# Weight loads from ScalarE's queue with the small ones first, and one weight's parts made per step of the filling

## The chip, the cores and the metric

The kernel runs on one core of a Trainium2 chip. Its time is the device time of one execution in microseconds (us); three executions give a median. Lower is better.

## What is computed

A batch of 128 graphs of 128 nodes with 384 features goes through two pre-norm attention layers, each added to its input. Cut to what matters:

```python
def L0(f, adj):                        # 12 heads of 32, additive attention, gated
    h  = einsum('bnd,ade->bane', f, W)
    th = tanh(h)
    a  = leaky(th @ w_src + swap(th @ w_dst), 0.2)
    a  = softmax(where(adj, a, -999))
    o  = elu(einsum('banm,bame->bane', a, h) + b)
    g  = sigmoid(f @ H_w.T + H_b)
    return g * o + (1 - g) * f

def L1(f, adj):                        # 6 heads of 64, dot-product attention
    q, k, v = f @ Wq + bq, f @ Wk + bk, f @ Wv + bv
    p = softmax(q @ k.T / 8 + where(adj, 0, -9e15))
    return (p @ v) @ Wf + bf

x = x + L0(relu(layernorm(x)), adj)
x = x + L1(relu(layernorm(x)), adj)
```

All tensors are float32; the six weights W, H_w.T, Wq, Wk, Wv, Wf are 384 x 384.

## The kernel before

One graph is a block: its 128 nodes lie on the 128 partitions. The kernel is a software pipeline written out by hand, with one program for each engine. Each program runs `body(t)` for t from 0 to 136 (`STEPS = NB + 9`), and in a step each instruction group works on the block `g = t - k` of its own stage k. The order of groups in a `body` is fixed in the code; engines meet only through semaphores, one for each named result (`after(eng, name, g)` waits until block g's result is there). ScalarE's steps are numbered one or two lower than VectorE's for the same work. The names are those of the trace without buffer numbers: `h0` and `h1` are the normalized inputs of the two layers, `h0T` and `h1T` their transposes (made by transposing DMAs from SyncE's queue), `th` the tanh, `lk` the first layer's scores, `p0m`, `p0n` its probabilities, `rows_d` a scattered copy of the destination terms, `z` the sum of both terms in PSUM, `res` the output.

A float32 matrix is multiplied as two float16 parts: `whi`, the scaled weight rounded, and `wlo`, what is left of it. ScalarE makes the high part (L398, three instructions for a weight, one for each 128 rows), VectorE the low part (L559, three as well, which read the weight and its high part).

Before the pipeline there is a set-up. SyncE issues 16 loads (L224): the six weights, the two attention vectors, and the biases; then the masks (L227) and the inputs (L238). VectorE takes each weight's largest magnitude (L524) and that of the small columns (L519 to L522), from which a scale for each weight is worked out (L528 to L549, with two small matmuls); the scales come when VectorE has run its steps 0 and 1. W_H and W_G (the first layer's two weights) are split at ScalarE's step 1 and VectorE's step 2. The second layer's four weights, W_Q, W_K, W_V and W_F, lie meanwhile in tiles that the pipeline needs later: W_Q in `lk`, W_K in `x1`, W_V in `p1`, W_F in `qkT`. They are split all together: by ScalarE before its step 2 (L491), by VectorE before its step 4 (L717). VectorE then adds to the output bias what the value bias gives (L722), and GpSimd splits gate bias and output bias into three bfloat16 parts each (L333 to L338), before its steps 3 and 6. TensorE waits for all low parts before its step 7 (L853).

In the steps that matter, ScalarE's order is: cast of `p0m` (L404), eight exponentials (L407), `h1` (L412), `th` (L417), `sdT` (L426), `p0n` (L430), `h0` (L445), gate (L450), `h0n` (L458), the scores (L462, L464), `hp` (L469), four exponentials (L479). VectorE's begins with L566 (reciprocal), L570 (statistics of the input), L574, L580 (`hp32`, which waits for `th`), L589 and L594.

## Time and profile before

| | before |
|---|---|
| median of three runs | 1870.3 us |
| the three runs | 1867.23, 1870.30, 1872.84 us |
| profiled execution | 1870.86 us |
| its span | 1868.9 us |
| TensorE busy | 1783.5 us, 95% |
| VectorE busy | 1762.9 us, 94% |
| ScalarE busy | 1758.8 us, 94% |
| GpSimd busy | 1187.4 us, 64% |
| mean granted TensorE clock | 0.992 of full speed |

The span is the time from the first to the last recorded instruction; what lies around it, 2.0 us here, is start and end. Shares are averages over the whole span, of which the first 100 us are set-up and filling and the last 20 draining; three engines are nearly full in between. PE is TensorE, PEld its weight loads, DVE VectorE, ACT ScalarE, POOL GpSimd, and SP or SPq SyncE and its queue.

### The profile page before, as it was taken

The page shows a single profiled execution, that of the slowest core. Times are in us where ns is not written, and L with a number is a line of the kernel's source. Part 1 is how long each engine was busy: PE and PEld are TensorE (multiplying, and loading weights), DVE is VectorE, ACT ScalarE, POOL GpSimd, SP SyncE. Part 2 cuts the span into 40 slices and gives each one's busy share as a digit, 9 for nine tenths or more (in the row PEclk, how much of TensorE's full clock was granted, in tenths as well). Part 3 has the DMA queues.
Part 4 walks back from the last instruction along what each step waited for, and adds up shares of the span by engine and source line. Part 5 has one row for each costly group of instructions (what it writes and reads, how often), then busy time and mean ns, then how long its engine had stood idle before and what let it go on. Part 6 is the DMA issues. An engine that isn't in the chain of part 4 may idle for free.

```text
span 1868.9 us, 55654 instructions
## 1 busy us (share of the span) xinstructions
PE 1783.5 (95%) x22153; PEld 1300.9 (70%) x22153; DVE 1762.9 (94%) x3892; ACT 1758.8 (94%) x4244; POOL 1187.4 (64%) x1594
## 2 busy tenths in 40 slices
PE   2599999999999999999999999999999999999996
PEld 1367777777777777777777777777777777777764
DVE  6899999999999999999999999999999999999984
ACT  3799999999999999999999999999999999999982
POOL 6666666666666666666666666666666666666642
PEclk9899999999999999999999999999999999999998
DMA  4567667677677677776776766766767677667651
GB/s 129 93 118 130 133 127 140 122 130 139 125 130 137 129 131 129 133 134 129 131 133 126 135 132 128 140 124 128 137 128 132 134 131 134 124 130 139 116 116 43
DMA packets 754179, 237.38 MB, mean 127 GB/s; under 512 B 717824, under 2 KB 753152, under 8 KB 753920
## 3 DMA queue, kind: packets, MB, share of 16 engines
q1 hardware_dynamic: 753920, 233.83, 66.5%
q8 instruction: 174, 2.85, 0.6%
q14 instruction: 85, 0.70, 0.1%
HBM read 31.61 MB, written 25.17 MB: 30 GB/s over the span
## 4 chain that ended last, share of the span: by engine, by line
PE 79%; DMA 8%; DVE 8%; ACT 2%; POOL 2%; issue 1%; SPq 1%; POOLq 0%; DVEq 0%
PE ps L738 12%; PE ps L739 11%; PE ps L741 11%; PE ps L752 5%; DMA p0Ta<-p0n 4%; PE ps L766 4%; PE ps L772 4%; PE ps L811 3%; PE ps L817 3%; PE ps L814 3%; PE ps L730 3%; PE ps L731 3%; PE ps L732 3%; PE ps L792 3%; PE ps L789 3%; PE ps L786 3%
## 5 line engine op out<-in xcount | busy, mean ns | idle before, releaser
L367 POOL TENSOR_TENSOR eh<-fexp,hq 128x384 f32<-128x384 f32 x128 | 128.1, 1001 | 352.1 <-DVE fexp L598 352.1
L407 ACT ACTIVATE lk<-lk,mx 128x128 f32<-128x128 f32 x1024 | 313.9, 390 | 0.1
L738 PE MATMUL ps<-whi,h0T 128*128 128x384 f16 x768 | 253.1, 330 | 14.4 <-DMA h0T<-h0n 9.2
L739 PE MATMUL ps<-wlo,h0T 128*128 128x384 f16 x768 | 252.7, 329 | 0.0
L440 ACT ACTIVATE p<-ps,mx 128x128 f32<-128x128 f32 x768 | 208.8, 367 | 9.9 <-DVE mx L586 9.9
L371 POOL TENSOR_TENSOR h0n<-h,h0n 128x384 f16<-128x384 f32 x128 | 118.2, 923 | 112.1 <-ACT h0n L458 112.1
L378 POOL TENSOR_TENSOR hp<-hp 128x384 f16<-128x384 f32 x128 | 114.2, 893 | 91.8 <-ACT hp L469 91.7
L741 PE MATMUL ps<-whi,h0T 128*128 128x384 f16 x768 | 168.9, 329 | 0.0
L479 ACT ACTIVATE lk<-lk,mx 128x128 f32<-128x128 f32 x512 | 163.9, 405 | 4.2 <-DVE mx L638 4.2
L594 DVE TENSOR_TENSOR p0n<-lk,p0n 128x1024 f16<-128x1024 f32 x128 | 156.0, 1219 | 0.2 <-ACT p0n L430 0.2
L646 DVE TENSOR_REDUCE mx<-lk 128x8 f32<-128x1024 f32 x128 | 154.2, 1205 | 0.1
L352 POOL TENSOR_TENSOR p0m<-lk,p0m 128x512 f16<-128x512 f32 x128 | 148.5, 1160 | 0.4 <-ACT p0m L404 0.3
L464 ACT ACTIVATE lk<-ps,inv 128x1024 f32<-128x1024 f32 x128 | 142.8, 1115 | 0.0
L701 DVE SCALAR_TENSOR_TENSOR qkT<-ps,inv,qkb 128x768 f32<-128x768 f32 x128 | 130.3, 1018 | 10.4 <-PE ps L817 9.3
L363 POOL TENSOR_TENSOR h1n<-h,h1n 128x384 f16<-128x384 f32 x128 | 117.2, 916 | 27.4 <-ACT h1n L422 18.4
L430 ACT CAST p0n<-lk 128x1024 f16<-128x1024 f32 x128 | 134.3, 1050 | 0.0
L586 DVE TENSOR_REDUCE mx<-ps 128x6 f32<-128x768 f32 x128 | 122.6, 958 | 8.0 <-PE ps L752 5.0
L380 POOL TENSOR_TENSOR xh<-xin,hq 128x384 f32<-128x384 f32 x128 | 129.3, 1010 | 0.0
L738 PE MATMUL ps<-whi,h1T 128*128 128x384 f16 x384 | 126.2, 329 | 1.7 <-DMA h1T<-h1n 1.7
L789 PE MATMUL ps<-h1T,wlo 128*128 128x128 f16 x1152 | 127.0, 219 | 0.0
L786 PE MATMUL ps<-h1T,whi 128*128 128x128 f16 x1152 | 127.0, 219 | 0.0
L792 PE MATMUL ps<-h1T,whi 128*128 128x128 f16 x1152 | 127.0, 219 | 0.0
(188 smaller groups left out, 6935.6 us busy)
## 6 DMA issues: line engine op xcount, KB each, us to landing
xin<-in_x SPq DMA_DIRECT2D x128, 192.0 KB, 2.7
out_x<-res SPq DMA_DIRECT2D x128, 192.0 KB, 2.9
adj<-in_adj SPq DMA_DIRECT2D x16, 128.0 KB, 2.7
h0T<-h0n SPq DMA_TRANSPOSE x128, 2.8
rows_d<-sdT SPq DMA_DIRECT2D x128, 6.0 KB
p0Tb<-p0m SPq DMA_TRANSPOSE x128, 3.1
p0Ta<-p0n SPq DMA_TRANSPOSE x128, 4.4
h1T<-h1n SPq DMA_TRANSPOSE x128, 2.8
```

What stands on the lines that cost most here:

```text
L352: nc.gpsimd.tensor_tensor(p0m[:, g % 2, 1], lk[:, g % 3, 2 * AB:A, :], p0m[:, g % 2, 0], ALU.subtract).then_inc(s["p0Tb_lo"], 1)
L407: last = nc.scalar.activation(lk[:, g % 3, h, :], lk[:, g % 3, h, :], ACT.Exp, bias=mx0[:, g % 2, h:h + 1])
L440: last = nc.scalar.activation(p1[:, g % 2, n, m, :], bank(B_S + n)[:, m, :], ACT.Exp, bias=mx1[:, g % 2, n, m:m + 1])
L479: last = nc.scalar.activation(lk[:, g % 3, h, :], lk[:, g % 3, h, :], ACT.Exp, bias=mx0[:, g % 2, h:h + 1])
L594: nc.vector.tensor_tensor(p0n[:, g % 2, 1], lk[:, g % 3, 0:2 * AB, :], p0n[:, g % 2, 0], ALU.subtract).then_inc(s["p0Ta_lo"], 1)
L646: nc.vector.tensor_reduce(mx0[:, g % 2, 0:2 * AB], lk[:, g % 3, 0:2 * AB, :], AX_X, ALU.max, negate=True).then_inc(s["mx0a"], 1)
L738: mm(dst, xT[:, 0, c, :], whi[:, w, c, :], start=(c == 0 and bias is None), stop=False)
L739: mm(dst, xT[:, 0, c, :], wlo[:, w, c, :], start=False, stop=False)
L741: last = mm(dst, xT[:, 1, c, :], whi[:, w, c, :], start=False, stop=(c == KC - 1 and stop))
L786: mm(ps[:, B_QK + 0, m * N:(m + 1) * N], whi[:, W_Q, k, m * P:(m + 1) * P], h1T[:, g % 2, 0, k, :], start=(k == 0), stop=False)
L789: mm(ps[:, B_QK + 0, m * N:(m + 1) * N], wlo[:, W_Q, k, m * P:(m + 1) * P], h1T[:, g % 2, 0, k, :], start=False, stop=False)
L792: last = mm(ps[:, B_QK + 0, m * N:(m + 1) * N], whi[:, W_Q, k, m * P:(m + 1) * P], h1T[:, g % 2, 1, k, :], start=False, stop=(k == KC - 1))
```

## The change

The 16 loads are issued from ScalarE's queue, at the head of its program, instead of from SyncE's, and their order is another: the four small tensors that the maxima need (b, bv and two columns of biases) first, then W, w_dst, w_src, H_w.T, Wq, Wk, Wv, Wf, and last the biases that are used later. SyncE's program now begins with masks and inputs.

The split of the second layer's weights is spread: ScalarE makes the high parts of W_Q, W_K, W_V and W_F before its steps 2, 3, 4 and 5, and VectorE the low parts before its steps 4, 5, 6 and 7. ScalarE's one wait for all low parts before step 4 becomes a wait for those of W_Q before step 4 and for those of W_V before step 6. TensorE waits for W_V's before step 7 and for W_F's before step 9.

The two scratch tiles of the bias split, `split_rest` and `part`, are no longer tensors of their own; they lie in slots 5 and 4 of `x1`. `project` gets a parameter that no call uses. GpSimd's program has the same instructions in the same order.

```diff
-        split_rest = sb("split_rest", [96, D])
-        part = sb("part", [96, D], BF16)
...
-        bfr = res[:, 1, :]
-        hbr, rest = res[:, 0, :], split_rest[:]
+        bfr, split_rest = res[:, 1, :], x1[:, 5, :]
+        part = x1[:, 4, 0:D // 2].bitcast(BF16)
+        hbr, rest = res[:, 0, :], split_rest[0:96]
...
         @block.sync
-            for n, dst, src in (
-                    (6, b0r[:], on_rows(b, P)), (W_H, w32(W_H), W), (7, w_ds[:, 0, :], on_rows(w_dst, P)),
...
-                sp.dma_start(dst, src).then_inc(w_loaded[n], 16)
...
         @block.scalar
+            for n, dst, src in (
+                    (6, b0r[:], on_rows(b, P)), (9, bvc[:], bv), (14, mcol[:, 0, :], Hb_c), (15, mcol[:, 1, :], bf_c),
+                    (W_H, w32(W_H), W), (7, w_ds[:, 0, :], on_rows(w_dst, P)), (8, w_ds[:, 1, :], on_rows(w_src, P)),
+                    (W_G, w32(W_G), HwT), (W_Q, w32(W_Q), Wq), (W_K, w32(W_K), Wk), (W_V, w32(W_V), Wv), (W_F, w32(W_F), Wf),
+                    (10, bfr, on_rows(bf, P)), (11, hbr, on_rows(H_b, P)), (12, qkb[:, 0, :], bq), (13, qkb[:, 1, :], bk)):
+                nc.scalar.dma_start(dst, src).then_inc(w_loaded[n], 16)
...
-                if t == 1 + 1:
-                    for m in (W_Q, W_K, W_V, W_F):
-                        for c in range(KC):
-                            weight(m, c)
+                if 0 <= t - 1 - 1 < 4:
+                    for c in range(KC):
+                        weight((W_Q, W_K, W_V, W_F)[t - 1 - 1], c)
                 if t == 2 + 2:
-                    act.wait_ge(wlo_done, 6 * KC)
+                    act.wait_ge(wlo_done, 3 * KC)
+                if t == 6:
+                    act.wait_ge(wlo_done, 5 * KC)
...
+                if 0 <= t - 4 < 4:
+                    weight((W_Q, W_K, W_V, W_F)[t - 4], t - 4 + 2)
                 if t == 4:
-                    for k, m in enumerate((W_Q, W_K, W_V, W_F)):
-                        weight(m, k + 2)
...
                 if t == 7:
+                    pe.wait_ge(wlo_done, 3 * KC)
+                if t == 7:
+                    pe.wait_ge(wlo_done, 4 * KC)
+                if t == 7:
+                    pe.wait_ge(wlo_done, 5 * KC)
+                if t == 9:
                     pe.wait_ge(wlo_done, 6 * KC)
```

SyncE's queue at its start, before, from the last weight on:

```order
L224 DMA qkT<-in_Wf 128x1152
L224 DMA bvc<-in_bv 128x3
L224 DMA res<-in_bf 128x384
L224 DMA mcol<-in_Hb_c 128x3
L224 DMA mcol<-in_bf_c 128x3
L224 DMA res<-in_H_b 128x384
L224 DMA qkb<-in_bq 128x3
L224 DMA qkb<-in_bk 128x3
L227 DMA adj<-in_adj 128x1024 x2
L238 DMA xin<-in_x 128x384 x3
```

And ScalarE's program at its start, with the change:

```order
L394 DMA b0r<-in_b 128x32
L394 DMA bvc<-in_bv 128x3
L394 DMA mcol<-in_Hb_c 128x3
L394 DMA mcol<-in_bf_c 128x3
L394 DMA lk<-in_W 128x1152
L394 DMA w_ds<-in_w_dst 128x384
L394 DMA w_ds<-in_w_src 128x384
L394 DMA lk<-in_HwT 128x1152
L394 DMA lk<-in_Wq 128x1152
```

The columns `bvc` and `mcol` have moved from behind the last weight to ahead of the first, and masks and inputs (`adj`, `xin`) no longer stand behind any weight.

ScalarE before, where the weights are split (`whi<-lk` is W_Q, `x` W_K, `p` W_V, `qkT` W_F):

```order
L469 CAST hp<-hp 128x12x32
L398 ACTIVATE whi<-lk,scl 128x384 x3
L398 ACTIVATE whi<-x,scl 128x384 x3
L398 ACTIVATE whi<-p,scl 128x384 x3
L398 ACTIVATE whi<-qkT,scl 128x384 x3
L417 ACTIVATE th<-ps,inv 128x384
```

And with the change at the turn from its step 3 to its step 4 (the lines are one lower than before):

```order
L461 ACTIVATE lk<-ps,inv 128x512
L463 ACTIVATE lk<-ps,inv 128x1024
L468 CAST hp<-hp 128x12x32
L478 ACTIVATE lk<-lk,mx 128x128 x4
L397 ACTIVATE whi<-p,scl 128x384 x3
L403 CAST p0m<-lk 128x512
L406 ACTIVATE lk<-lk,mx 128x128 x8
```

Each weight but W_Q now stands between the four exponentials that end a step and the cast and eight exponentials that begin the next.

VectorE before, ahead of its step 4:

```order
L559 SCALAR_TENSOR_TENSOR wlo<-lk,scl,whi 128x384 x3
L559 SCALAR_TENSOR_TENSOR wlo<-x,scl,whi 128x384 x3
L559 SCALAR_TENSOR_TENSOR wlo<-p,scl,whi 128x384 x3
L559 SCALAR_TENSOR_TENSOR wlo<-qkT,scl,whi 128x384 x3
L722 SCALAR_TENSOR_TENSOR res<-res,ps 128x384
```

And with the change from the end of step 4 into step 5:

```order
L686 TENSOR_TENSOR sdn<-sd,sdn 128x2x3x4
L696 TENSOR_SCALAR nmr<-mv,rstd 128x1
L559 SCALAR_TENSOR_TENSOR wlo<-x,scl,whi 128x384 x3
L570 BN_STATS bst<-xin 128x6
L580 SCALAR_TENSOR_TENSOR hp<-ps,fac,b0r 128x384
L589 TENSOR_TENSOR ths<-th,w_ds 128x768
```

W_K's low parts stand at the head of step 5, and those of W_V and W_F in the same way at the heads of steps 6 and 7.

## Rows read from the trace of the kernel before

**Rows 1.** the page's part 4, the chain of the whole span by engine.

```profile
PE 79%; DMA 8%; DVE 8%; ACT 2%; POOL 2%; issue 1%; SPq 1%; POOLq 0%; DVEq 0%
```

**Rows 2.** 100 us stretches: length; busy PE, PEld, DVE, ACT, POOL; clock, DMA share, GB/s.

```profile
1600.00:1700.00 100.00, 100.00 (x1274) 73.95 (x1272) 97.77 (x219) 99.14 (x241) 65.82 (x88) 1.00 0.70 134
...
sum 1700.00, PE 1690.13 PEld 1241.59 DVE 1649.09 ACT 1669.52 POOL 1107.63; mean PE 99.42 PEld 73.03 DVE 97.01 ACT 98.21 POOL 65.15
```

**Rows 3.** the chain piece by piece, filling: start us, us, what.

```profile
64.67 0.66 POOL res L333
...
68.09 0.92 POOL fb L338
...
78.75 2.45 ACT lk L407 x8
...
100.04 0.87 PE ps L766 x6
```

**Rows 4.** VectorE's timeline to 24 us: start us, us, instruction, [idle before <-releaser].

```profile
16.63 0.16 DVE L519 TENSOR_REDUCE wmax<-bvc 128x1 f32<-128x3 f32 x1 [5.07 <-DMA mcol<-in_bf_c]
...
19.96 1.34 DVE L524 TENSOR_REDUCE wmax<-qkT 128x1 f32<-128x1152 f32 x1
...
22.82 0.15 DVE L538 TENSOR_TENSOR wall<-wmax,floors 128x2 f32<-128x2 f32 x1
```

**Rows 5.** DMA issues in the first 20 us: KB each, us from issue to landing.

```profile
qkT<-in_Wf SPq DMA_DIRECT2D x1, 576.0 KB, 9.9
xin<-in_x SPq DMA_DIRECT2D x3, 192.0 KB, 7.5
```

**Rows 6.** the timeline of SyncE's queue (SPq) to 20 us.

```profile
1.18 0.42 SPq L224 DMA_DIRECT2D lk<-in_W  x1
...
4.60 0.48 SPq L224 DMA_DIRECT2D qkT<-in_Wf  x1
...
8.71 2.66 SPq L227 DMA_DIRECT2D adj<-in_adj  x2
```

**Rows 7.** stretches of 1 us, the same columns.

```profile
2.00:3.00 1.00, 0.00 (x0) 0.00 (x0) 0.00 (x0) 0.00 (x1) 0.69 (x3) 1.00 0.46 46
...
11.00:12.00 1.00, 0.00 (x0) 0.00 (x0) 0.56 (x1) 0.00 (x0) 0.86 (x3) 1.00 1.03 424
```

**Rows 8.** GpSimd's timeline in the set-up.

```profile
9.85 8.05 POOL L317 TENSOR_SCALAR_AFFINE_SELECT rows_d<-rows_d 96x512 f16<-96x512 f16 x12
```

**Rows 9.** ScalarE's timeline in the filling.

```profile
39.03 1.63 ACT L398 ACTIVATE whi<-lk,scl 128x384 f16<-128x384 f32 x3
...
43.59 1.62 ACT L398 ACTIVATE whi<-qkT,scl 128x384 f16<-128x384 f32 x3
45.67 0.58 ACT L417 ACTIVATE th<-ps,inv 128x384 f32<-128x384 f32 x1 [0.46 <-PE ps L741]
...
56.81 0.58 ACT L417 ACTIVATE th<-ps,inv 128x384 f32<-128x384 f32 x1 [0.49 <-PE ps L741]
...
74.67 0.69 ACT L462 ACTIVATE lk<-ps,inv 128x512 f32<-128x512 f32 x1 [2.75 <-PE ps L774]
...
78.05 0.62 ACT L404 CAST p0m<-lk 128x512 f16<-128x512 f32 x1
```

**Rows 10.** VectorE's timeline, and L559 on W_K: ns min/median/max.

```profile
49.26 0.95 DVE L589 TENSOR_TENSOR ths<-th,w_ds 128x768 f32<-128x768 f32 x1
...
57.42 0.62 DVE L580 SCALAR_TENSOR_TENSOR hp<-ps,fac,b0r 128x384 f32<-128x384 f32 x1 [1.98 <-ACT th L417]
...
82.31 0.62 DVE L580 SCALAR_TENSOR_TENSOR hp<-ps,fac,b0r 128x384 f32<-128x384 f32 x1 [1.67 <-ACT th L417]
...
L559 DVE SCALAR_TENSOR_TENSOR wlo<-x,scl,whi x3: 606/852/1348, 41.9 to 43.7; 128x384 f16<-128x384 f32 x3
```

**Rows 11.** GpSimd's L371 at 49.30, and all of L371: ns min/median/max.

```profile
49.30 1.68 POOL L371 TENSOR_TENSOR h0n<-h,h0n 128x384 f16<-128x384 f32 x1 [5.11 <-ACT h0n L458]
...
L371 POOL TENSOR_TENSOR h0n<-h,h0n x128: 911/917/1678, 26.2 to 1780.0; 128x384 f16<-128x384 f32 x128
```

More of the change, by code:

```diff
@@ L215, in _ @@
         def _(sp):
-            def on_rows(v, rows):
-                return v.rearrange("(o n) -> o n", o=1).to_broadcast([rows, v.shape[0]])
-            for n, dst, src in (
-                    (6, b0r[:], on_rows(b, P)), (W_H, w32(W_H), W), (7, w_ds[:, 0, :], on_rows(w_dst, P)),
-                    (8, w_ds[:, 1, :], on_rows(w_src, P)), (W_G, w32(W_G), HwT), (W_Q, w32(W_Q), Wq), (W_K, w32(W_K), Wk),
-                    (W_V, w32(W_V), Wv), (W_F, w32(W_F), Wf), (9, bvc[:], bv), (10, bfr, on_rows(bf, P)), (14, mcol[:, 0, :], Hb_c), (15, mcol[:, 1, :], bf_c),
-                    (11, hbr, on_rows(H_b, P)), (12, qkb[:, 0, :], bq), (13, qkb[:, 1, :], bk)):
-                sp.dma_start(dst, src).then_inc(w_loaded[n], 16)
             def load_adj(c):
@@ L396, in _, with on_rows @@
         def _(act):
+            def on_rows(v, rows):
+                return v.rearrange("(o n) -> o n", o=1).to_broadcast([rows, v.shape[0]])
+            for n, dst, src in (
[4 more added lines that the diff above has]
+                nc.scalar.dma_start(dst, src).then_inc(w_loaded[n], 16)
             def weight(m, c):
@@ L732, in values_of, with project @@
                 return mm(dst, pT[:, 1, :], v[:, 0, :], start=False, stop=True)
-            def project(dst, xT, w, bias=None, stop=True):
+            def project(dst, xT, w, bias=None, start=True, stop=True):
                 if bias is not None:
@@ L737, in project @@
                 for c in range(KC):
-                    mm(dst, xT[:, 0, c, :], whi[:, w, c, :], start=(c == 0 and bias is None), stop=False)
+                    mm(dst, xT[:, 0, c, :], whi[:, w, c, :], start=(c == 0 and bias is None and start), stop=False)
                     mm(dst, xT[:, 0, c, :], wlo[:, w, c, :], start=False, stop=False)
```

## The prediction

> **What bounds the kernel now.** I read first the chain of the whole span by engine [rows 1]: TensorE holds 79% of it, so the bulk of the time is a steady state that TensorE sets. The 100 us stretches [rows 2] say the same: over 1700 us from 100 on it is busy 99.42 of 100 us, at the full clock (2.4 GHz). The change touches nothing that runs there, so what it can move is the filling: the chain reaches the first transposes of the second layer's scores (L766 of block 0) at 100.04 us [rows 3], and from there TensorE follows itself. The question is when that instruction starts. So I read the filling's chain piece by piece, and for each engine the timeline around the moved instructions.
>
> The filling has two parts. Up to 22.97 us VectorE takes the maxima of the weights, with the loads behind it. Then the pipeline fills, and the chain changes engines nearly every microsecond.
>
> **Part 1, the loads.** Before, VectorE stood 5.07 us for the small bias columns (L519), which lay behind all the weights in one queue [rows 4]; meanwhile the weights had come. From 19.96, where the last weight's maximum starts, to the end of L538 it is 3.01 us (22.82 + 0.15 - 19.96) [rows 4]. With the small loads first, nothing but the last weight is left to wait for. It was issued at 4.60 and landed 9.9 us later, at 14.5 [rows 5, 6]. If that stayed, the maxima would end at 14.5 + 0.1 + 3.0 = 17.6.
>
> It won't stay. Three loads more stand ahead of the weights; on the old queue an issue took 0.50 us ((8.71 - 1.18) / 15 [rows 6]), so 1.5 us. And SyncE no longer issues the weights, so its mask and input loads, the first of which stood at 8.71 [rows 6], start at about 0.7 and run beside them: two of 128 KB (128 partitions of 1024 bytes) and three of 192 KB [rows 5], 0.85 MB, at 424 GB/s [rows 7] 2.0 us of all the DMA engines. Part of this fills time in which the engines had little: 46 GB/s between 2 and 3 us [rows 7]. Of the two together (3.5 at most) I take 2.3: the last weight lands at 16.8, the maxima end at 16.9 + 3.0 = 19.9, and **the gain is 3.1 us**. Bounds: both in full, 1.8 us of gain; both but 0.9 us inside the empty start, 4.5. I stay between because the engines run near 424 GB/s once started, so bytes count. GpSimd, whose set-up ends at 17.9 (9.85 + 8.05) [rows 8], is not late for 19.9.
>
> That 424 GB/s is one queue's. The Trainium skill, "DMA: Bandwidth & Descriptors", section "Issuing engines are not separate DMA queues", says that loads started from several engines run on the same 16 DMA engines and interleave, and that only the sequencer's issue time is saved. No run here shows two issuing queues together yet; by that rule the gain comes from the order of the loads and not from the queue, which is case C below.
>
> ScalarE's 16 issues end near 8.5 us (0.7 + 16 x 0.5), and its first arithmetic comes only after the maxima: the queue costs it nothing.
>
> **Part 2, the weight parts** (in the times of the trace of before; part 1 shifts them all). ScalarE made twelve high parts from 39.03 to 45.2 and then still stood 0.46 us for th [rows 9]: they were free, hidden behind a transposing DMA and TensorE's projection. Now three stay, and three each come at the start of its steps 3, 4 and 5 (right before L404). Three cost about 1.52 us, (43.59 - 39.03) / 3 [rows 9]. VectorE loses nine low parts at its step 4 and is ready early, but the chain doesn't pass there.
>
> - L371. At 49.30 it took 1.68 us against a median of 0.917 [rows 11], beside VectorE's L589, which started at 49.26 [rows 10]. L589 needs th, which ends at 46.25 (45.67 + 0.58 [rows 9]), and is now over by 48: L371 goes back to 0.92, the h0T transpose starts 0.76 earlier and its matmuls end at 56.05. The Trainium skill, "SBUF — State Buffer", section "Who interferes with whom", says that a VectorE instruction with two SBUF inputs contends with a GpSimd one that reads SBUF. The trace agrees (1.68 beside L589, 0.92 else), and the rule speaks against the step 4 item below.
> - Step 3. L479 starts at 51.75 and ends at 53.0, the three parts of W_K at 54.55, L404 and the eight exponentials of L407 (0.52 + 2.45) at 57.5. th could have started at 56.1 and starts at 57.5, against 56.81, for which ScalarE had stood 0.49 us [rows 9]. ScalarE is now what is late, and **+0.75 us** (0.7 rounded up for the copy behind it) passes on by sdT.
> - Step 4. The chain goes over GpSimd's bias parts, 64.67 to 69.0 [rows 3]. W_V's three parts on ScalarE delay th by 0.35 more, but later in this step ScalarE stood 2.75 us for z [rows 9]: no cost. On VectorE three two-input instructions now run beside the bias parts. One took 0.61 alone and up to 1.35 us beside GpSimd [rows 10], and one collision is worth 0.76 (first item). I take **0.6 us**, ends 0 and 1.5.
> - Step 5. L404 ended at 78.67 (78.05 + 0.62) [rows 9] and L407 started at 78.75, on the chain [rows 3]: 0.08 us of cover, so W_F's three parts cost **1.45 us** in full. th, hp32 and the exchange between VectorE and GpSimd down to the next L479 follow. VectorE's own three parts are hidden: it stood 1.67 us before L580 at 82.31 [rows 10] and would now wait longer.
> - Low parts of W_K: VectorE stood 1.98 us before L580 at 57.42 [rows 10]: hidden.
> - TensorE waits for the last weight at step 9; it is made in VectorE's step 7, long done. The wait on the output bias is where it was, and GpSimd's sequence is the same, so "later" names nothing that moves there. The two scratch tiles lie in x1's slots 4 and 5, first written at VectorE's steps 10 and 11: nothing.
>
> **The sum.** Filling: +0.75 + 0.6 + 1.45 = +2.8 (ends 1.5 and 4.4). Loads: -3.1. Together **-0.3 us**. The profiled execution took 1870.86 us, 1868.9 of it span, so 1870.6 by its own count; it lies 0.56 above the median of 1870.3, which with the same difference becomes **1870.0**. What was free in ScalarE's waiting has been put where ScalarE is needed, and that eats the earlier start.
>
> **The rivals.**
> (A) Well hidden: loads -4.5, filling +0.5, since VectorE is early after step 4. 1866.3. For it: VectorE stands before L580 in each of these steps [rows 10]. Against it: ScalarE's 0.08 us at step 5.
> (C) Issue and bytes add up: gain 1.8, filling 2.8: +1.0, 1871.3. For it: 424 GB/s leaves no room, and the rule on issuing engines above would have it so. Against it: the idle first 3 us.
> (D) Slower. Every spread part lands on the chain: ScalarE's three groups of 1.52 (4.6) and nine VectorE parts at 1.26 instead of 0.61 (5.9), whose slowed GpSimd partners hold the chain: +10.5 - 3.1 = +7.4, 1877.7. It decides once three parts beside GpSimd (at 1.35 each 4.0 us) take longer than VectorE's idle time before L580, 1.98 and 1.67 us [rows 10], plus what th comes later. Against it: the bias parts of step 4 are the only place where the chain stays on GpSimd for long.
> (E) The steady state settles otherwise. One stretch has TensorE busy for 100.00 of 100 us where the mean is 99.42 [rows 2]. All like it would be 17 x 0.58 = 9.9 us faster, 1860.4; as much the other way 1880. No mechanism in the trace leads from the filling to this.
>
> **How the numbers follow.** Forecast 0.63, A 0.13, C 0.15, D 0.03, E 0.06 (0.04 of it faster). A measurement of this kernel tells about 0.3%, 5.6 us, from no change; the three runs shown spread over 5.6 us by themselves. Forecast, A and C lie within it: same 0.91; faster 0.04 (E); slower 0.05 (D and the rest of E). The range takes the bounds of the sum (-4.5 + 1.5 = -3.0 and -1.8 + 4.4 = +2.6) about 1870.3 and 1 us of the runs' own scatter: 1866.3 to 1873.6, rounded at A.
>
> **What would show it.** In the profile of the changed kernel: the last weight's maximum (L524's, on qkT) starts near 16.9 and L538 ends near 19.9; the wait on mcol is gone. Behind it, the second th near 42.6, then an L371 of 0.92 us; the third th near 54.4 with no idle time before it; L407 of step 5 between 77.8 and 78.4; the first L766 between 98 and 102, nearest 99.7, and the stretches behind it as before. Wrong if the last weight lands past 18 (the loads), if L766 moves by much more or less than the loads and the 2.8 us give (something in the filling that I held for hidden), or if the stretches past 100 differ, which nothing above explains.

## The result and the profile after

| | before | changed |
|---|---|---|
| median | 1871.21 us (20 runs) | 1874.18 us (20 runs) |
| lowest, highest | 1867.23, 1873.45 | 1872.12, 1876.55 |
| profiled execution, its span | 1870.86, 1868.9 us | 1873.54, 1871.6 us |
| first L766 (block 0) | 100.04 us | 102.76 us |
| second L766 (block 1) | 114.31 us | 117.38 us |

The ratio is 1.0017, with a 95% interval of 1.0010 to 1.0024: the changed kernel is 3.2 us slower, 1.9 to 4.5. By the 0.3% that the prediction set for telling a difference this is "the same"; with twenty runs of each it is a small but certain loss, where -0.3 us was forecast and 1873.6 was the upper end. (The kernel before measured 0.9 us more here than the 1870.3 of its first three runs.)

The page's head and its part 1 for the changed kernel:

```profile
span 1871.6 us, 55656 instructions
...
PE 1786.2 (95%) x22153; PEld 1301.5 (70%) x22153; DVE 1762.5 (94%) x3892; ACT 1756.1 (94%) x4244; POOL 1188.5 (64%) x1594
```

The steady state didn't move. The sum row of the 100 us stretches from 100 to 1800, with the columns of [rows 2]:

```profile
sum 1700.00, PE 1690.34 PEld 1241.04 DVE 1650.00 ACT 1669.00 POOL 1107.13; mean PE 99.43 PEld 73.00 DVE 97.06 ACT 98.18 POOL 65.13
```

TensorE is busy 99.43 of 100 us there, against 99.42. Most of the loss is there at the first L766, which comes at 102.76, 2.72 us later than in [rows 3]. The second row here answers to it (TensorE's timeline: start us, us, instruction, idle before and what ended it; the first row is used below):

```profile
74.44 1.46 PE L772 MATMUL ps<-maskb,identb 128*128 128x512 bf16 x3 [5.04 <-DMA rows_d<-sdT]
...
102.76 0.88 PE L766 MATMUL ps<-ident,p 128*128 128x128 f32 x6 [1.24 <-ACT p L439]
...
117.38 0.82 PE L766 MATMUL ps<-ident,p 128*128 128x128 f32 x6
```

But the filling isn't over there. In the kernel before, the chain stays on TensorE from 100.04 on. In the changed kernel it passes the first L766 by: from 99.8 to 115.7 us it runs over VectorE, GpSimd's cxn and the transposing DMA behind it, and only then to TensorE and the second L766:

```profile
111.01 4.69 DMA cxT<-cxn
```

The second L766 comes 3.07 us late, the third and fourth by the same 3.07: from the second on, blocks follow each other every 13.75 us. That is the better landmark, and it has a column of its own below.

(Farther on the lag wanders, in this profile between 3.1 and about 1 us, because single blocks take up to 2 us more than 13.75; see the last section. That the spans differ by 2.7 us, close to the lag at L766, is therefore in part luck; the 3 us are those of the twenty runs.)

**The loads.** VectorE's timeline in the set-up, answering to [rows 4]:

```profile
13.23 2.78 DVE L524 TENSOR_REDUCE wmax<-lk 128x1 f32<-128x1152 f32 x2 [2.44 <-DMA lk<-in_HwT]
15.93 0.15 DVE L519 TENSOR_REDUCE wmax<-bvc 128x1 f32<-128x3 f32 x1
...
19.19 1.34 DVE L524 TENSOR_REDUCE wmax<-qkT 128x1 f32<-128x1152 f32 x1
...
22.05 0.15 DVE L538 TENSOR_TENSOR wall<-wmax,floors 128x2 f32<-128x2 f32 x1
```

The wait for the small columns is gone, as forecast, and VectorE takes the last five weights' maxima without a break from 13.23 on, with one idle time of 2.44 us ahead of them. Yet L538 ends at 22.20 (22.05 + 0.15), only 0.77 us before the 22.97 of the kernel before. The last weight's maximum starts at 19.19, where 16.9 was forecast. VectorE did not stand for the last weight at all: its last wait was for H_w.T (the second weight), and from the start at 13.23 to the end of L538 it worked for 8.97 us without a break. The DMA issues of the first 20 us (KB each, us from issue to landing), and when some of them were issued, first on SyncE's queue, then on ScalarE's:

```profile
xin<-in_x SPq DMA_DIRECT2D x3, 192.0 KB, 6.2
lk<-in_W ACTq DMA_DIRECT2D x1, 576.0 KB, 6.8
...
lk<-in_HwT ACTq DMA_DIRECT2D x1, 576.0 KB, 9.1
...
qkT<-in_Wf ACTq DMA_DIRECT2D x1, 576.0 KB, 11.8
adj<-in_adj SPq DMA_DIRECT2D x2, 128.0 KB, 3.8
```

```profile
0.72 0.90 SPq L216 DMA_DIRECT2D adj<-in_adj  x2
1.67 1.41 SPq L227 DMA_DIRECT2D xin<-in_x  x3
```

```profile
2.60 0.46 ACTq L394 DMA_DIRECT2D lk<-in_W  x1
...
7.08 0.67 ACTq L394 DMA_DIRECT2D qkT<-in_Wf  x1
```

The first weight was issued at 2.60 and landed 6.8 us later, at 9.4; before it landed at 1.18 + 4.5 = 5.7. H_w.T was issued at 4.11 and landed at 13.2, where before it was 8.8 (2.59 + 6.2). The last one was issued at 7.08 and landed at 18.9, before at 14.5: both are 4.4 us late. The inputs were issued from 1.67 to 3.1 and on their way until about 9. The 1 us stretches (the last two columns are the DMA engines' share and GB/s):

```profile
2.00:3.00 1.00, 0.00 (x0) 0.00 (x0) 0.00 (x0) 0.00 (x0) 0.69 (x3) 1.00 0.41 123
...
6.00:7.00 1.00, 0.00 (x0) 0.00 (x0) 0.00 (x0) 0.00 (x0) 1.00 (x2) 1.00 0.75 278
...
8.00:9.00 1.00, 0.00 (x0) 0.00 (x0) 0.00 (x0) 0.00 (x0) 1.00 (x2) 1.00 0.89 269
...
11.00:12.00 1.00, 0.00 (x0) 0.00 (x0) 0.00 (x0) 0.46 (x1) 0.86 (x3) 1.00 1.01 416
```

From 6 to 7 and from 8 to 9 us the engines are 75 and 89% busy but move 278 and 269 GB/s; from 11 to 12 they move 416. That the inputs are the slow ones is not shown by this: the two attention vectors, w_dst and w_src, are on their way in the same stretches (issued at 3.08 and 3.56, landed 8.2 us later), and the kernel before has such a stretch without any mask or input:

```profile
5.00:6.00 1.00, 0.00 (x0) 0.00 (x0) 0.33 (x1) 0.00 (x0) 1.00 (x4) 1.00 0.84 184
```

**The filling.** ScalarE's timeline, answering to [rows 9]:

```profile
53.54 0.61 ACT L403 CAST p0m<-lk 128x512 f16<-128x512 f32 x1
54.05 2.45 ACT L406 ACTIVATE lk<-lk,mx 128x128 f32<-128x128 f32 x8
56.40 0.57 ACT L416 ACTIVATE th<-ps,inv 128x384 f32<-128x384 f32 x1
...
76.49 0.69 ACT L461 ACTIVATE lk<-ps,inv 128x512 f32<-128x512 f32 x1 [5.07 <-PE ps L774]
...
79.74 1.61 ACT L397 ACTIVATE whi<-qkT,scl 128x384 f16<-128x384 f32 x3
81.26 0.60 ACT L403 CAST p0m<-lk 128x512 f16<-128x512 f32 x1
81.77 2.44 ACT L406 ACTIVATE lk<-lk,mx 128x128 f32<-128x128 f32 x8
```

And GpSimd's, with [rows 3] and [rows 11] beside it (res L333 and fb L338 of before are L322 and L327 here):

```profile
48.63 0.91 POOL L360 TENSOR_TENSOR h0n<-h,h0n 128x384 f16<-128x384 f32 x1 [5.53 <-ACT h0n L457]
...
64.24 1.07 POOL L322 TENSOR_SCALAR res<-res,scl 128x384 f32<-128x384 f32 x1
...
68.47 0.91 POOL L327 TENSOR_TENSOR fb<-x 32x384 bf16<-32x384 f32 x1
69.46 1.75 POOL L341 TENSOR_TENSOR p0m<-lk,p0m 128x512 f16<-128x512 f32 x1
```

L371 (now L360) at 48.63 takes 0.91 us, as forecast. The third th starts at 56.40, 0.41 earlier than before, where the start was 0.77 earlier: step 3 costs 0.36. Then the bias parts take 64.24 to 69.38 (68.47 + 0.91), 5.14 us instead of 4.36, and p0m behind them 1.75 us; before it took 1.16. The matmuls for z at 74.44 take 1.46 us, against 0.82 in the kernel before, whose row is:

```profile
73.47 0.82 PE L772 MATMUL ps<-maskb,identb 128*128 128x512 bf16 x3 [3.57 <-DMA rows_d<-sdT]
```

So z reaches ScalarE at 76.49, 1.82 us later than the 74.67 of [rows 9], after 5.07 us of waiting. With the start 0.77 us earlier, and without the 0.36 of step 3, step 4 cost 2.23 us. W_F's parts at 79.74 and the cast at 81.26 stand without a gap before the eight exponentials at 81.77, which are 3.02 us later than in [rows 3].

### The profile page after: what moved, and what is told of

It is laid out like the page before. It is cut to its first block, busy times and chain, and to the rows that moved or that the text cites. A ratio compares the mean times of both kernels' runs of the same rounds, so it can differ in the third digit from the quotient of the medians.

```text
span 1871.6 us, 55656 instructions
## 1 busy us (share of the span) xinstructions
PE 1786.2 (95%) x22153; PEld 1301.5 (70%) x22153; DVE 1762.5 (94%) x3892; ACT 1756.1 (94%) x4244; POOL 1188.5 (64%) x1594
## 4 chain that ended last, share of the span: by engine, by line
PE 77%; DVE 9%; DMA 8%; POOL 2%; ACT 1%; issue 1%; SPq 1%; ACTq 0%; POOLq 0%; DVEq 0%
PE ps L738 11%; PE ps L741 11%; PE ps L739 11%; PE ps L752 5%; DMA p0Ta<-p0n 4%; PE ps L766 4%; PE ps L772 4%; PE ps L811 3%; PE ps L817 3%; PE ps L814 3%; PE ps L730 3%; PE ps L731 3%; PE ps L732 3%; PE ps L792 3%; PE ps L789 3%; PE ps L786 3%
## 5 line engine op out<-in xcount | busy, mean ns | idle before, releaser
L360 POOL TENSOR_TENSOR h0n<-h,h0n 128x384 f16<-128x384 f32 x128 | 117.4, 917 | 112.6 <-ACT h0n L457 112.6
L594 DVE TENSOR_TENSOR p0n<-lk,p0n 128x1024 f16<-128x1024 f32 x128 | 156.9, 1226 | 0.2 <-ACT p0n L429 0.2
L786 PE MATMUL ps<-h1T,whi 128*128 128x128 f16 x1152 | 127.0, 219 | 0.0
L792 PE MATMUL ps<-h1T,whi 128*128 128x128 f16 x1152 | 127.0, 219 | 0.0
L817 PE MATMUL ps<-h1T,whi 128*128 128x128 f16 x1152 | 127.0, 219 | 0.0
```

What stands on the lines that cost most here:

```text
L594: nc.vector.tensor_tensor(p0n[:, g % 2, 1], lk[:, g % 3, 0:2 * AB, :], p0n[:, g % 2, 0], ALU.subtract).then_inc(s["p0Ta_lo"], 1)
L786: mm(ps[:, B_QK + 0, m * N:(m + 1) * N], whi[:, W_Q, k, m * P:(m + 1) * P], h1T[:, g % 2, 0, k, :], start=(k == 0), stop=False)
L792: last = mm(ps[:, B_QK + 0, m * N:(m + 1) * N], whi[:, W_Q, k, m * P:(m + 1) * P], h1T[:, g % 2, 1, k, :], start=False, stop=(k == KC - 1))
L817: last = mm(ps[:, B_QK + 1, m * N:(m + 1) * N], whi[:, W_K, k, m * P:(m + 1) * P], h1T[:, g % 2, 1, k, :], start=False, stop=(k == KC - 1))
```

## The experiments

All times of landmarks are of one profiled execution of each kernel; medians are of 8 to 12 runs (20 for the changed kernel), each beside 17 to 33 runs of the kernel before. "Maxima end" is the end of L538, "1st L766" and "2nd L766" the starts for blocks 0 and 1. The ratio isn't exactly that of the two medians (they differ by up to 0.0008, 1.5 us); the intervals in the text are the ratio's. Beside the changed kernel's own, five of the intervals exclude 1: those of parts alone, small ones first, the two kernels with later bias parts, and the later start.

| kernel | maxima end | 1st L766 | 2nd L766 | median | before beside it | ratio (95%) |
|---|---|---|---|---|---|---|
| before | 22.97 | 100.04 | 114.31 | 1871.21 | | |
| changed | 22.20 | 102.76 | 117.38 | 1874.18 | 1871.21 | 1.0017 (1.0010 to 1.0024) |
| loads alone | 21.72 | 100.81 | 115.46 | 1873.48 | 1871.80 | 1.0004 (0.9994 to 1.0013) |
| parts alone | 22.93 | 103.23 | 117.03 | 1874.10 | 1871.80 | 1.0015 (1.0006 to 1.0024) |
| small ones first, SyncE's queue | 19.59 | 98.64 | 113.84 | 1869.78 | 1871.80 | 0.9989 (0.9980 to 0.9997) |
| loads alone, inputs held back | 19.48 | 96.88 | 112.40 | 1871.52 | 1871.80 | 1.0000 (0.9991 to 1.0010) |
| low parts alone | 22.95 | 99.94 | 114.97 | 1871.76 | 1871.89 | 1.0007 (0.9996 to 1.0018) |
| bias parts later | 22.95 | 101.18 | 121.71 | 1878.09 | 1871.89 | 1.0034 (1.0023 to 1.0044) |
| inputs held back, bias parts later | 20.83 | 98.01 | 119.60 | 1877.31 | 1871.89 | 1.0026 (1.0014 to 1.0038) |
| changed, inputs held back | 19.70 | 101.63 | 117.43 | 1873.07 | 1871.89 | 1.0008 (0.9999 to 1.0017) |
| changed, W_F at step 4 | 22.15 | 100.95 | 116.59 | 1873.29 | 1872.25 | 1.0005 (0.9996 to 1.0014) |
| small, weights, inputs, late biases | 19.44 | 97.48 | 111.69 | 1870.50 | 1872.25 | 0.9994 (0.9985 to 1.0003) |
| inputs first, one queue | 21.59 | 100.81 | 115.81 | (one run) | | |
| small, weights, inputs; low parts spread | 19.44 | 97.53 | 111.73 | 1870.78 | 1872.25 | 0.9995 (0.9986 to 1.0004) |
| later start | 26.71 | 104.31 | 119.49 | 1875.75 | 1872.05 | 1.0022 (1.0013 to 1.0030) |

### The loads alone

```diff
         @block.sync
-                    (6, b0r[:], on_rows(b, P)), (W_H, w32(W_H), W), (7, w_ds[:, 0, :], on_rows(w_dst, P)),
...
-                sp.dma_start(dst, src).then_inc(w_loaded[n], 16)
...
         @block.scalar
+                    (6, b0r[:], on_rows(b, P)), (9, bvc[:], bv), (14, mcol[:, 0, :], Hb_c), (15, mcol[:, 1, :], bf_c),
...
+                nc.scalar.dma_start(dst, src).then_inc(w_loaded[n], 16)
```

> The kernel before with the first part of the change alone: the 16 loads from ScalarE's queue, small ones first; weight parts as before. Theory T (the DMA engines need the same time for all 5.2 MB in any order, and masks and inputs now pass ahead of the last weight): the last weight lands near 18.9 as in the changed kernel, the maxima end at 22.2 instead of 22.97, the first L766 is 0.8 us earlier (99.3) and the median 0.8 lower. Rival R (the loads are slow in the changed kernel for a reason that lies in the other edits): the last weight lands before 17 and the maxima end before 20.5, so 2.5 us or more are gained.

The DMA row of the last weight, which was issued at 7.42:

```profile
qkT<-in_Wf ACTq DMA_DIRECT2D x1, 576.0 KB, 11.2
```

It landed at 18.6, the maxima ended at 21.72, 1.25 us earlier than before. That is the changed kernel's loads again, so they are slow by themselves. L766 was 0.8 us later than before nevertheless (the second one 1.15). At the second th the 1.25 us had shrunk to 0.6 (six matmuls of L850 took 2.81 us, where they had 2.17), at the exponentials of step 5 to 0.45, and the rest was lost behind them. TensorE's clock was granted at 0.83 of full speed from 90 to 100, where the kernel before had 1.00; that this is the cause is not shown. One profile can't tell less than about 1 us here: "bias parts later" has the same instructions as the kernel before up to step 8, and its L850 took 2.96 us and its second th came 0.76 us later. The interval (-1.1 to +2.4 us) holds both 0 and the forecast.

### Inputs held back, with the loads on ScalarE's queue

```diff
         @block.sync
+            sp.wait_ge(w_loaded[W_V], 16)
             load_adj(0)
```

on top of the loads alone.

> The first part of the change alone as in the first run of this batch, with one wait more: SyncE issues masks and inputs only once Wv has landed, so that nothing runs beside the weights. Theory T: the last weight lands before 16.5 and the maxima end near 19 to 19.5, 3 us or more earlier than before, if the inputs then come in time. Rival R (ScalarE's queue itself issues or moves slower): the last weight still lands at 18 or later and the maxima end at 21.5 or later.

The last weight's DMA row, and VectorE's timeline at its maximum and at the end of the maxima (L539 is L538 here):

```profile
qkT<-in_Wf ACTq DMA_DIRECT2D x1, 576.0 KB, 10.3
```

```profile
16.45 1.35 DVE L525 TENSOR_REDUCE wmax<-qkT 128x1 f32<-128x1152 f32 x1
...
19.32 0.16 DVE L539 TENSOR_TENSOR wall<-wmax,floors 128x2 f32<-128x2 f32 x1
```

Issued at 6.11, it landed at 16.4, and the maxima ended at 19.48: 3.5 us earlier than before and 2.2 earlier than with the inputs beside the weights. ScalarE's queue moves weights as well as SyncE's (next run: 16.6); what cost 2.2 us is what runs beside them. It shows twice: the last weight was issued 1.3 us earlier (6.11 for 7.42) and landed 0.9 us sooner after its issue (10.3 for 11.2). The same set-up with the bias parts later reached 20.83 instead of 19.48, so the 2.2 us are good to about 1 us. L766 was 3.2 us earlier, the second L766 1.9. The median was not lower, and that is taken up under the last experiment.

### The new order on SyncE's queue

```diff
         @block.sync
-                    (6, b0r[:], on_rows(b, P)), (W_H, w32(W_H), W), (7, w_ds[:, 0, :], on_rows(w_dst, P)),
...
+                    (6, b0r[:], on_rows(b, P)), (9, bvc[:], bv), (14, mcol[:, 0, :], Hb_c), (15, mcol[:, 1, :], bf_c),
+                    (W_H, w32(W_H), W), (7, w_ds[:, 0, :], on_rows(w_dst, P)), (8, w_ds[:, 1, :], on_rows(w_src, P)),
...
                 sp.dma_start(dst, src).then_inc(w_loaded[n], 16)
```

> The kernel before with the new order of the loads, but all on SyncE's queue, so that masks and inputs still stand behind every weight. Theory T: the last weight lands at 14.5 + 1.5 = 16 at most, the maxima end near 19 and all behind is 3.5 to 4 us earlier: first L766 near 96.3, the median 3.5 to 4 us lower. Rival R (the maxima can't end much before 22 in this order, because VectorE's own chain of maxima is the bound): they end between 21.5 and 22.3 and under 1 us is gained.

VectorE's timeline at the last weight's maximum and at the first statistics of an input:

```profile
16.57 1.35 DVE L524 TENSOR_REDUCE wmax<-qkT 128x1 f32<-128x1152 f32 x1
...
20.49 0.56 DVE L570 BATCH_NORM_STATS2 bst<-xin 128x6 f32<-128x384 f32 x1 [0.90 <-DMA xin<-in_x]
```

The last weight landed at 16.6 and the maxima ended at 19.59, 3.4 us earlier than before. But the inputs stand last in this queue, and now VectorE waits 0.90 us for the first of them: a new wait takes part of the gain. L766 was 1.4 us earlier (the second 0.5) and the median 2.0 lower, with an interval (0.6 to 3.7 us lower) that doesn't reach 0: the smallest edit of all gave the only gain that is clear of the noise. My expectation had the full 3.5 to 4.

### Inputs first, one queue

```diff
         @block.sync
+            load_adj(0)
+            load_adj(1)
+            for g in range(3):
+                sp.dma_start(xin[:, g % 6, :], x[g]).then_inc(x_loaded[g % 6], 16)
...
+                    (6, b0r[:], on_rows(b, P)), (9, bvc[:], bv), (14, mcol[:, 0, :], Hb_c), (15, mcol[:, 1, :], bf_c),
...
-            load_adj(0)
```

> One queue (SyncE's), masks and inputs first, then the changed kernel's order of loads. It tells the bytes ahead of the weights from the second queue. Theory T (bytes and their packets count, not the queue): the last weight lands at 18 to 19 and the maxima end at 21.3 to 22.3, as with two queues, though the first weight may land earlier or later. Rival R (two queues that interleave slow each other): the last weight lands before 17.5, the maxima end before 20.7.

```profile
qkT<-in_Wf SPq DMA_DIRECT2D x1, 576.0 KB, 10.1
```

```profile
18.57 1.34 DVE L528 TENSOR_REDUCE wmax<-qkT 128x1 f32<-128x1152 f32 x1
```

Issued at 8.29, the last weight landed at 18.4, and the maxima ended at 21.59, close to the 21.72 and 22.20 of the runs with two queues. So one queue doesn't avoid the loss once masks and inputs pass ahead of the weights. It doesn't follow that the same thing costs it: here the last weight was issued 1.9 us later than with the small ones first (8.29 for 6.38), behind the five issues, and took no longer from there (10.1 us for 10.2). With two queues about half of the 2.2 us lay in later issues and the rest in slower landing. Whether bytes or issue time is the price is not told apart.

### The weight parts alone, and VectorE's part of them alone

```diff
-                if t == 1 + 1:
-                    for m in (W_Q, W_K, W_V, W_F):
...
+                if 0 <= t - 1 - 1 < 4:
+                    for c in range(KC):
+                        weight((W_Q, W_K, W_V, W_F)[t - 1 - 1], c)
...
-                    for k, m in enumerate((W_Q, W_K, W_V, W_F)):
-                        weight(m, k + 2)
+                if 0 <= t - 4 < 4:
+                    weight((W_Q, W_K, W_V, W_F)[t - 4], t - 4 + 2)
```

The upper hunk is ScalarE's, the lower VectorE's; both kernels have the changed kernel's waits, and the second has only the lower hunk.

> The kernel before with the second part alone: one weight's parts per step on ScalarE and VectorE, with the waits of the changed kernel; the loads as before. Theory T: the parts cost what the changed kernel shows, 2.72 + 0.77 = 3.5 us at the first L766 (103.5 instead of 100.04), and the median is 3 to 4 us higher. Rival R: if the second queue or the earlier start is what disturbed the filling, this one costs 1.5 us or less.

> The kernel before with only VectorE's low parts spread over its steps 4 to 7; ScalarE makes all high parts before its step 2, as before. Theory T (both engines' parts cost: VectorE's collide with GpSimd's bias parts and p0m at step 6, ScalarE's stand in full at its step 5): the first L766 comes 1.0 to 1.6 us later than before (101.0 to 101.6), against 3.2 with both spread, and ScalarE's parts account for the other 1.8. Rival R (VectorE's parts are hidden everywhere, ScalarE's cost everything): L766 within 0.4 us of 100.04.

ScalarE's timeline at the third z (L462) and at the exponentials of step 5 (L407), with both spread:

```profile
77.14 0.69 ACT L462 ACTIVATE lk<-ps,inv 128x512 f32<-128x512 f32 x1 [5.06 <-PE ps L775]
...
82.42 2.44 ACT L407 ACTIVATE lk<-lk,mx 128x128 f32<-128x128 f32 x8
```

and with VectorE's low parts alone:

```profile
74.56 0.69 ACT L462 ACTIVATE lk<-ps,inv 128x512 f32<-128x512 f32 x1 [2.74 <-PE ps L776]
...
78.64 2.45 ACT L407 ACTIVATE lk<-lk,mx 128x128 f32<-128x128 f32 x8
```

Both spread: z 2.5 us and the exponentials 3.7 us later than in [rows 9] and [rows 3], L766 3.2 us later, and the median 2.3 us higher (2.8 by the ratio, 1.1 to 4.5). Low parts alone: z and the exponentials within 0.11 us of before, L766 at 99.94, though the second L766 is 0.66 us late, and the interval reaches from -0.7 to +3.4 us. By its landmark the rival won for VectorE, and the reason is visible on GpSimd:

```profile
64.91 0.70 POOL L334 CAST fb<-res 96x384 bf16<-96x384 f32 x1
...
68.98 1.16 POOL L352 TENSOR_TENSOR p0m<-lk,p0m 128x512 f16<-128x512 f32 x1
```

The bias parts are slowed just as much here (63.76 to 68.90, 5.14 us). The run starts them 0.9 us earlier, because VectorE is through its step 4 early and L371 isn't slowed, and p0m keeps its 1.16 us. When ScalarE's parts are spread as well, that lead is gone and p0m falls on VectorE's L594: 1.75 us with both spread here, in the changed kernel, and in the changed kernel with the inputs held back. So all of the 3.2 us come with ScalarE's nine moved instructions, in part by what they line up with. ScalarE's parts spread alone were not run.

### W_F's high parts at step 4

```diff
-                if 0 <= t - 1 - 1 < 4:
+                if 0 <= t - 1 - 1 < 3:
                     for c in range(KC):
-                        weight((W_Q, W_K, W_V, W_F)[t - 1 - 1], c)
+                        weight((W_Q, W_K, W_V)[t - 1 - 1], c)
+                if t == 4:
+                    for c in range(KC):
+                        weight(W_F, c)
```

in the changed kernel.

> The changed kernel with W_F's high parts on ScalarE made together with W_V's, before its step 4, where it stands 5.07 us for z, instead of before its step 5. Theory T (step 5 has no cover, step 4 has): the eight exponentials of step 5 start 1.4 us earlier than the changed kernel's 81.77 (80.3), the first L766 comes about 1.2 us earlier (101.5) and the median falls by about 1 us against the changed kernel. Rival R (the late z alone sets the filling, W_F's parts are covered): exponentials and L766 don't move by more than 0.4 us.

```profile
75.58 0.69 ACT L461 ACTIVATE lk<-ps,inv 128x512 f32<-128x512 f32 x1 [2.56 <-PE ps L777]
...
79.66 2.44 ACT L406 ACTIVATE lk<-lk,mx 128x128 f32<-128x128 f32 x8
```

The exponentials start 2.1 us earlier than in the changed kernel (79.66 for 81.77) and L766 1.8 us earlier: 1.2 of it is W_F's own, the rest is z (75.58 for 76.49), since p0m falls beside another instruction and takes 1.16 us again. ScalarE waited 2.56 us for z even so: the second weight was hidden there in full. At the second L766 0.8 us of it was left. The median was 1.0 above the before beside it, where the changed kernel's is 3.0 above. The direction is as expected; the interval (-0.7 to +2.6 us) is too wide for the size.

### The changed kernel with the inputs held back

The same wait as above, in the changed kernel.

> The changed kernel with one wait more: SyncE issues masks and inputs only once Wv has landed. Theory T: the maxima end at 19.5 instead of 22.2 and the rest of the filling costs what it cost in the changed kernel, so L766 comes 2.5 to 3 us earlier than its 102.76 (about 100.1), and the median falls from 3 us above before to about 0.3 above it, which is what the prediction said for an unhindered start. Rival R2: L766 falls as said but the median stays 2 us or more above before.

Maxima at 19.70, 2.5 us earlier, as expected; L766 at 101.63, only 1.1 us earlier than the changed kernel's. The second th, at 43.59, had already lost 1.2 of the 2.5, 0.9 of it in L850's matmuls (3.10 us for 2.17), whose time differs from run to run. At the second L766 nothing of the gain was left (117.43 for 117.38). The median was 1.2 above before, where the first L766 gives +1.6 and the second +3.1, and not the +0.3 that I expected.

### The output bias parts later

The change's description speaks of this, its edit doesn't contain it.

```diff
-                if t == 6:
+                if t == 8:
                     pool.wait_ge(bias_done, 1)
```

> The kernel before with GpSimd's three parts of the output bias made before its step 8 instead of its step 6, which the change's description speaks of but its edit does not do. Theory T: they are 4.35 us on the chain, and the wait of ScalarE for z behind them (2.75 us at 74.67) is all that can be gained there: the third z comes 2.7 us earlier, part of it is given back at step 8, and the first L766 is 1 to 2.7 us earlier. Rival R (they are as dear at step 8, since the chain then runs between VectorE and GpSimd): L766 is not earlier, or later by up to 2 us.

> The loads on ScalarE's queue with masks and inputs held back until Wv has landed (the run that reached L766 at 96.88), and the output bias parts at step 8. Theory T: the two gains add, 3.2 and 1 to 2.7: L766 at 94 to 96. If what is won in the filling stays, the median is 4 to 6 us lower than before; rival R2 (an earlier start of the steady state is given back in it, as the run with the held-back loads hints, whose L766 was 3.2 us earlier and whose median was not): the median is within 1.5 us of that of before.

The chain of the first of the two around step 8 (start us, us, what):

```profile
94.59 0.74 POOL res L333
...
98.09 0.92 POOL fb L338
...
99.07 1.91 POOL p0m L352
...
102.29 3.67 DMA rows_d<-sdT
```

At step 6 they are in the way of one z. At step 8 they are again: the chain comes from VectorE over rstd into them, p0m waits behind them and takes 1.91 us, and the rows_d transfer behind it 3.67. TensorE then waits 4.0 us for it, and the second L766 is 7.4 us late (5.3 in the second kernel). The first kernel's median is 6.2 us higher, the second's 5.4. At the first L766 (+1.1) the rival was right; for what lies one block behind it, it was still too small. The gains did not add.

### Inputs before the late biases, and the low parts spread besides

```diff
+                    (W_G, w32(W_G), HwT), (W_Q, w32(W_Q), Wq), (W_K, w32(W_K), Wk), (W_V, w32(W_V), Wv), (W_F, w32(W_F), Wf)):
...
             load_adj(0)
+            load_adj(1)
+            for g in range(3):
+                sp.dma_start(xin[:, g % 6, :], x[g]).then_inc(x_loaded[g % 6], 16)
+            for n, dst, src in (
+                    (10, bfr, on_rows(bf, P)), (11, hbr, on_rows(H_b, P)), (12, qkb[:, 0, :], bq), (13, qkb[:, 1, :], bk)):
...
```

> The kernel before with all loads on SyncE's queue in this order: small ones, weights, masks and inputs, and the late biases last. Theory T: the last weight lands near 16.5 and the maxima end near 19.6 as in the run with the small ones first on SyncE's queue, and the inputs are there in time, so that VectorE's 0.90 us for them is gone: the first GpSimd subtraction after the ELU is 2.5 to 3.4 us earlier than 73.04, and the median 2 to 3 us lower than before. Rival R2 (the start's gain is given back later): median within 1 us of before.

> The second run of this batch with VectorE's low parts spread over its steps 4 to 7 and ScalarE's high parts all before its step 2: what of the change did not cost. Theory T: as the second run, 2.5 to 3.4 us earlier at the first GpSimd subtraction after the ELU and at L766, median 2 to 3 us below before. Rival: VectorE's parts collide with GpSimd once the start is early, and it is 1 us behind the second run.

In both the maxima ended at 19.44, VectorE no longer waited for inputs, and L766 came at 97.5, 2.5 us earlier than before. The medians were 1.75 and 1.5 us lower, with intervals that just reach past a ratio of 1. The three kernels with the small loads first on one queue measured 1.5 to 2.0 us less than before, the first of them clear of the noise, and so 4.5 to 5 less than the changed kernel; none of the three is told from the others.

### A later start

```diff
+            for m, k in ((W_V, 9), (W_F, 10), (W_K, 11)):
+                nc.vector.tensor_reduce(wall[:, k:k + 1], w32(m).rearrange("p c n -> p (c n)"), AX_X, ALU.max,
+                                        apply_absolute_value=True)
             dve.wait_ge(w_loaded[7], 16)
```

> The kernel before with three maxima taken once more by VectorE before the scales (their results go to columns that nothing reads), 3 x 1.26 = 3.8 us of delay with nothing else moved. It tells whether a shift of the start passes to the end. Theory T (it does: the changed kernel's 2.7 us at the first L766 are its 3 us at the end): maxima end at 26.7, the first L766 at 103.8, the median 3.8 us higher. Rival R2 (the steady state takes up part of a shift, so that held-back loads gained nothing): the median rises by less than 2 us.

Maxima at 26.71 (+3.74), L766 at 104.31 (+4.3), median +3.7, interval 2.4 to 5.6 us. This shift of the start, a delay, reached the end about one for one. That makes the changed kernel's 2.7 us at the first L766 (3.07 at the second) its 3 us. The kernel with the inputs held back was 3.2 us early at L766 and gained nothing (its interval excludes more than 1.7 us). Of that lead 1.25 us were gone one block later: its second L766 was 1.9 us early. As in the changed kernel, the chain passed the first L766 by:

```profile
105.98 4.74 DMA cxT<-cxn
```

In its profile the lead was 2.2 us at 700 us and nearly gone at 1000, over single long blocks. I have no cause for these that a run shows.

## Why the prediction was wrong

**What held.** The bound (steady state untouched, everything decided in the filling) is shown by the sum row, by L766 and by the later start, with one correction: "from there TensorE follows itself" is true of the kernel before from the first L766 on; in the changed kernel the chain still changed engines until shortly before the second. Here that was worth 0.35 us (3.07 for 2.72), with the bias parts later 6.3. The wait on mcol is gone, L371 is back at 0.92, ScalarE's queue costs ScalarE nothing (its issues ended at 10.1 us, not at 8.5). W_F's parts at step 5 cost 1.2 us where 1.45 was forecast. W_K's at step 3 cost 0.36, for 0.75. The three small edits at nothing (bias wait, scratch tiles, TensorE's waits) stayed nothing.

**The step that failed** is in part 1: "Of the two together (3.5 at most) I take 2.3: the last weight lands at 16.8 ... the gain is 3.1 us". The last weight landed at 18.9 and the gain was 0.77, below even the lower bound of 1.8. It landed past the 18 us that the prediction had named as its sign of being wrong. Two sizes in it were wrong, and both are measured. With the small loads first and no inputs ahead, the last weight lands at 16.3 to 16.7 in five kernels (in one, with held-back inputs and later bias parts, at 17.8) instead of 14.5: 1.8 to 2.2 us, where 1.5 was taken from issue times alone. Masks and inputs ahead of or beside the weights cost 2.2 us more (18.6 for 16.4), where 2.0 was the whole price at 424 GB/s and part of it was to vanish in the empty start. Nothing vanished: the two add, and 4.4 us of delay eat up what the earlier small loads gave. My bound counted the inputs' bytes at the weights' rate and the issues at 0.50 us. Beside the other queue the issues of Wq and Wk took 1.12 and 0.73 us, and in two of the stretches that all loads share they moved 278 and 269 GB/s together. Which of the two carries the cost is open.

The step also had the wrong wait: "nothing but the last weight is left to wait for". In the changed kernel VectorE's last wait was for H_w.T, 4.4 us late like the last weight, and its own 8.97 us of work behind it set the end of the maxima. The sum didn't suffer from that, because the weights land about as far apart as VectorE takes for each (the four behind H_w.T within 5.7 us, and 1.26 us for a maximum).

The case I called C, that issue and bytes add up, is the one that came true, and its own size was short by 1 us. The Trainium skill's rule stood behind it: "DMA: Bandwidth & Descriptors", section "Issuing engines are not separate DMA queues". These runs agree with it, as far as they go: with nothing beside them the weights took until 16.4 on ScalarE's queue and 16.6 on SyncE's, and with the inputs ahead 18.4 on one queue and 18.6 to 18.9 on two.

**The second term**, +2.8 us for the filling, measured 3.5 (2.72 + 0.77), within its bounds of 1.5 to 4.4. (The ends of its items add up to 2.2 and 3.7; the prediction doesn't say where 1.5 and 4.4 come from.) The item for step 4, 0.6 us with 1.5 as its upper end, was mis-sized and measured 2.23: the bias parts were slowed by 0.79 (4.36 to 5.14), p0m by 0.59 more, and the three z matmuls of L772 took 1.46 instead of 0.82 us, which I hadn't priced. The granted clock shows what happened to these: in the kernel before it was 2.4 GHz from 73.0 to 74.5, and L772 ended at 74.29; in the changed kernel L772 started at 74.44, behind 5.04 us in which TensorE stood, and the clock was at 1.2 GHz from 74.5 on. The rule of the Trainium skill, "SBUF — State Buffer", section "Who interferes with whom", that I set against this item holds in the trace: three low parts take 1.66 us alone, 2.15 and 2.57 beside GpSimd, and GpSimd's parts are 0.79 longer.

With the loads' term as measured and mine for the filling, the sum would have been -0.8 + 2.8 = +2.0, and with both as measured +2.7, against +3.2 (1.9 to 4.5). The forecast centre and range were wrong. The range's upper end also has a slip in it: 1870.3 + 2.6 + 1 is 1873.9 and not 1873.6, and the measured 1874.18 lies above either. Of the 4.2 us between 1870.0 and 1874.18, 0.9 is the kernel before, which the twenty runs put higher than the first three.

## What to carry to other kernels

Before moving a load ahead, count what it passes: here transfers that nobody waited for yet made the ones that VectorE did wait for about 2 us later, from a second queue as well as from the same one. Work that an engine does inside one of its waits is free, as the twelve high parts were; spreading it evenly over later steps makes it cost what those steps have no idle time for, so place it by the waits and not by the count. And try the smallest piece of an edit alone: here the order of 16 loads was worth about 2 us, and everything built around it lost about 5. Follow a filling until the distance of the blocks is the steady one, and not only to the first instruction that looks steady.

## What the runs showed that I had not expected

A delay of 3.7 us at the start cost 3.7 us at the end, but leads of 1.4 to 3.2 us at the first L766 gave 0 to 2, in no order of size. The second L766 does better: over all kernels of the table the medians' differences from before lie within 2 us of it, where the first L766 is off by up to 7.5. What is left is in the steady state. There blocks follow each other every 13.75 us, except for some 5 to 13 in an execution that take 0.6 to 2 us more, most of them at the same block numbers in several kernels. In the kernel with the inputs held back one of them, at 863 us, has this piece in its chain:

```profile
859.84 5.22 DMA h1T<-h1n
```

A transposing DMA for h1T that took 5.22 us and whose median is 2.8. The same block is long, with an h1T transpose of 5.71 and 5.24 us, in the two other kernels that have the loads on ScalarE's queue and the high parts where they were ("loads alone" and "inputs held back, bias parts later"), and in no other kernel. So it isn't mere scatter; what delays it was not tried.

Nor had I expected that the place of six GpSimd instructions, 4.4 us in all, could be worth 6 us: at step 6 they stand on the chain and look dear, and two steps later they cost more than their own length.
